# Attention with a gated feed-forward on one core: where the probabilities of the odd units are added up

## The edit

by_vector(kb) is never true any more, so that the additions of all key blocks are in ADD_P, GpSimd's list; ADD_V is empty, and so is VectorE's strand of additions. GpSimd's strand places the three further additions of a unit by the same table entry as its others (2.82 tiles behind the tile's scores, VectorE's was 4.38). Its wait on its own earlier additions is now worked out: an addition waits for the last of the four before it that touches the same heads of the same unit, instead of for the fourth before it.

```diff
 def by_vector(kb):
-    return kb >= 6
+    return kb >= 99


 ADD_P = [i for i in RING if T_TILES[i][0] in ADDED and not by_vector(T_TILES[i][1])]
...
+def added_before(tiles, k):
+
+    n, _, _, heads = T_TILES[tiles[k]]
+    return max((m + 1 for m in range(max(0, k - 4), k) if T_TILES[tiles[m]][0] == n and set(heads) & set(T_TILES[tiles[m]][3])), default=0)
...
                     yield at_t(i) + TM["add"][0]
                     a = acc[:, heads[0]:heads[-1] + 1, 512 - width:512]
                     ln.wait_ge(s_p, i + 1)
-                    ln.wait_ge(s_ap, k - 3)
+                    ln.wait_ge(s_ap, added_before(ADD_P, k))
                     ln.wait_ge(s_pv, units(n) + 1)
```

## The computation

```python
def reference(x, Wq, bq, Wk, bk, Wv, bv, Wo, bo, weights, scale, bias):   # x: (8, 1024, 512) f32
    xn = _layernorm(x, axis=-1)
    # attention: 16 heads of 32, q/k/v = xn @ W.T + b
    scores = jnp.einsum('bhid,bhjd->bhij', q, k) / jnp.sqrt(jnp.asarray(dk, x.dtype))
    im = jnp.arange(L) % 256
    scores = jnp.where(im[:, None] >= im[None, :], scores, -1e30)
    probs = jax.nn.softmax(scores, axis=-1)
    attn = jnp.einsum('bhij,bhjd->bhid', probs, v)
    s = jnp.einsum('bld,ed->ble', out, Wo) + bo
    # gate
    w = (weights >= 0.0).astype(x.dtype) * 2.0 - 1.0
    y = jnp.clip(jnp.einsum('bsi,oi->bso', xn, w) * scale + bias, -100.0, 100.0)
    return x + s * _silu(y)
```

## Where the time went without the edit

| | |
|---|---|
| median of three runs | 1709.85 us (1706.7 to 1710.97) |
| the profiled execution | 1710.87 us, span 1709.1 us |
| granted TensorE clock, mean | 0.98 |
| TensorE busy | 1613.0 us, 94% of the span |
| VectorE busy | 1246.1 us, 73% |
| ScalarE busy | 1220.7 us, 71% |
| GpSimd busy | 1141.3 us, 67% |
| the chain that ended last, share of the span | TensorE 64%, ScalarE 9%, VectorE 9%, issue 8%, GpSimd 5% |

### Its profile

The page is one execution under the profiler, slowest core; times in us unless marked ns, Lnnn a source line. Parts: engine busy times, 40 slices in busy tenths (PEclk is TensorE's granted clock), DMA queues, the critical chain, the costliest instruction groups (busy, mean ns, idle before and its releaser), DMA issues.

```text
span 1709.1 us, 34201 instructions
## 1 busy us (share of the span) xinstructions
PE 1613.0 (94%) x11788; PEld 687.7 (40%) x11788; DVE 1246.1 (73%) x1890; ACT 1220.7 (71%) x3141; POOL 1141.3 (67%) x1142
## 2 busy tenths in 40 slices
PE   7888999999999999998999989999999999999977
PEld 3333344433444344443444434443344434444323
DVE  6777676877777877786777967778676787668763
ACT  4577878667877777677776777866777767777752
POOL 0065557885577767775687755788557786677787
PEclk8898999999999999999999999999999999999989
DMA  6413222333123322243122532234312332222111
GB/s 177 137 31 83 63 50 61 86 98 86 44 60 94 94 64 51 69 106 81 45 55 78 114 74 51 52 82 111 79 42 63 98 78 57 51 63 76 45 50 50
DMA packets 184398, 126.01 MB, mean 74 GB/s; under 512 B 106177, under 2 KB 158657, under 8 KB 183777
## 3 DMA queue, kind: packets, MB, share of 16 engines
q1 hardware_dynamic: 183744, 123.44, 28.8%
q10 hardware_dynamic: 480, 0.39, 0.1%
HBM read 41.42 MB, written 17.04 MB: 34 GB/s over the span
## 4 chain that ended last, share of the span: by engine, by line
PE 64%; ACT 9%; DVE 9%; issue 8%; POOL 5%; SPq 3%; DMA 2%; POOLq 0%; ACTq 0%; DVEq 0%
PE pJ L552 25%; PE pO L775 12%; PE pJ L756 8%; POOL acc L1262 4%; SPq L1366 3%; PE pS L729 3%; ACT pS L891 3%; PE pJ L644 3%; ACT PT L872 3%; PE pJ L752 3%; PE pJ L648 2%; PE pJ L645 2%; DVE acc L1139 2%; PE pS L711 2%; DVE mx L1098 1%
## 5 line engine op out<-in xcount | busy, mean ns | idle before, releaser
L872 ACT ACTIVATE PT<-pJ 128x512 f32<-128x512 f32 (+1 forms) x1088 | 614.2, 578 | 337.0 <-PE pJ L756 323.4
L1262 POOL TENSOR_TENSOR acc<-acc,PT 128x512 f32<-128x512 f32 (+1 forms) x640 | 779.8, 1251 | 14.4 <-PE pO L775 12.1
L756 PE MATMUL pJ<-QK 97*128 97x512 f16 (+3 forms) x1280 | 383.7, 319 | 9.8 <-ACT acc L872 8.8
L1112 DVE TENSOR_REDUCE mx<-pS 128x3 f32<-128x1536 f32 (+3 forms) x256 | 368.2, 1449 | 0.0
L1098 DVE TENSOR_REDUCE mx<-pS 128x1 f32<-128x384 f32 (+3 forms) x352 | 222.4, 634 | 103.2 <-PE pS L712 101.5
L1108 DVE TENSOR_REDUCE mx<-pJ 128x1 f32<-128x512 f32 (+3 forms) x256 | 147.7, 587 | 185.4 <-PE pJ L729 131.1
L775 PE MATMUL pO<-PT,V 128*32 128x512 f32 (+3 forms) x2816 | 265.4, 489 | 7.2 <-ACT PT L872 6.9
L891 ACT ACTIVATE pS<-pS,a 128x384 f32<-128x384 f32 (+3 forms) x512 | 262.9, 516 | 1.5
L552 PE MATMUL pJ<-xT,wh_q 128*128 128x512 f16 x512 | 196.2, 394 | 3.4 <-DVE xT L1078 3.4
L552 PE MATMUL pJ<-xT,wh_k 128*128 128x512 f16 x512 | 193.0, 380 | 2.1 <-DVE U L1206 2.1
L552 PE MATMUL pJ<-wh_v,xT 128*128 128x512 f16 x512 | 193.7, 383 | 0.4 <-ACT V L852 0.4
(11 more groups left out here) (165 smaller groups left out, 2767.1 us busy)
## 6 DMA issues: line engine op xcount, KB each, us to landing
QK<-sg SPq DMA_DIRECT2D x762, 64.0 KB, 2.0
xs<-in_x SPq DMA_DIRECT2D x60, 256.0 KB, 3.1
xr<-in_x SPq DMA_DIRECT2D x58, 256.0 KB, 3.1
out<-xr SPq DMA_DIRECT2D x58, 256.0 KB, 2.5
QK<-aT SPq DMA_DIRECT2D x256, 1.0 KB, 1.7
rq<-moved SPq DMA_DIRECT2D x128, 2.0 KB, 1.8
QK<-in_x SPq DMA_DIRECT2D x8, 256.0 KB, 3.9
QK<-in_mqk SPq DMA_DIRECT2D x2, 512.0 KB, 10.3
```

The source lines that it names most:

```text
L756: ins = e.matmul(slot[:, to:to + 512 - q0], k4[0:97, j, kc], q4[0:97, j, q0:512], start=True, stop=True)
L872: e.activation(probabilities_at(i), bank("t", i)[:, 0:cols], ACT.Exp, scale=SS).then_inc(s_p, 1)
L1112: e.tensor_reduce(mx[:, 1, part, :].rearrange("p (j q) -> p j q", q=4)[:, 0:3, qi], pS[:, :, c0:c0 + w], AX.X, ALU.max).then_inc(s_m0, 1)
L1262: e.tensor_tensor(a, a, PT[:, RING_AT[i] % NPT, 0:width * len(heads)].rearrange("p (j q) -> p j q", j=len(heads)), ALU.add).then_inc(s_ap, 1)
```

## Timing with the edit

The kernel needs nearly the same time, 0.39% less.

| | before | after |
|---|---|---|
| median | 1708.98 us (10 runs, 1706.7 to 1714.54) | 1703.78 us (10 runs, 1699.14 to 1706.01) |
| ratio to before | | 0.9961, 95% interval 0.995 to 0.9973 |
| the profiled execution | 1710.87 us, span 1709.1 us | 1699.14 us, span 1697.2 us |

The kernel became faster, by 0.39% (6.7 us on the median of before by the ratio, 4.6 to 8.5 us). The execution that was profiled after the change is the fastest of its ten, so the two traces stand 11.7 us apart, more than the medians.

The account below looks back on a forecast made before the run. The prediction took TensorE, busy 94% of the span, to bound the kernel. It summed 1709.9 - 2 (VectorE's relief) + 3.5 (GpSimd's lateness) + 1.6 (the end) = 1713 us, range 1705 to 1724.

Parts of the forecast that it names:

- What VectorE gives back: -2 us: VectorE's waits for GpSimd, 14.3 us outside the last unit, plus its busy time; part reaches TensorE through the maxima: -2 us.
- GpSimd reaches the gates, results and low halves later: +3.5 us: In crowded units GpSimd's lateness makes in-order ScalarE wait longer for clipped Y and holds up exponentials: +3.5 us.
- The three new ones fit, the direct cost in the middle is about zero: Mid-kernel, three more GpSimd additions per odd unit take 3.75 us of 4.9 us free before the row sums: about zero.
- At the end three additions stand behind a result: +1.6 us: In the last unit, GpSimd's three further additions follow a 1.25 us result and end at 1697.2, against VectorE's 1695.61: +1.6 us.
- The way to the other side: VectorE's 75 us and head-of-line waits outweigh GpSimd's lateness, shortening TensorE's waits 8 to 10 us: about 1703 us; chance 0.14.

## Review

### Why the prediction was wrong

**What made the kernel faster.** The main cause is a wait, not work. Before the change VectorE's additions stood in its in-order queue for GpSimd's additions, and once in each of six batches the split of the next batch's rows stood behind them. The split started late, the DMA that transposes it ended late, ScalarE waited for that DMA (6.9 us in six waits) with exponentials behind it, and TensorE waited for the exponentials. Moving the additions to GpSimd removed the stop: 1.2 us of that wait was left, and the time fell to 0.9961 of before. With VectorE waiting again at the same places but adding nothing, the kernel took 1710.55 us, ratio 1.0013. With that wait in the second odd unit of each batch alone (8 units of 32) it took 1709.14 us, ratio 0.9997. And with all additions left on VectorE, but placed 2.6 tiles later in those eight units, it took 1703.0 us, ratio 0.9972, with 0.2 us of the wait for the DMA. In this last comparison neither engine's work changed, and the splits took as long as before: it shows that the standing still in front of the split cost 4.8 us (2.6 to 7.2 us). That is most of the net gain of 6.7 us, but about half of what the middle of the kernel gained: the 6.7 us and the 3.0 us that the end lost (below), 9.7 us. The rest is not settled (below).

**"What VectorE gives back: -2 us."** This is the step that failed most. The prediction had the right row, 24.4 us of standing still for GpSimd, 14.3 us of it outside the last unit, and then gave it and the busy time together 2 us, by looking at what TensorE reads from VectorE directly, the maxima. It did not ask what stood next in VectorE's order. The six stops of 2.17 to 2.58 us sum to 14.2 us, and placing the additions later in those units, so that the split passed ahead of two of the three, gained 4.8 us, about a third of it. The waits put back without the additions cost 0.0052 of the time in all units, 8.9 us (about 3 us either way), and 6.2 us in the eight units alone; what the other 24 add, 2.7 us, is within the intervals and stays open. These two figures hold more than the wait: VectorE's splits then ran beside GpSimd's further additions and took 5.8 us and 1.5 us longer in all than after the change.

**The busy time itself.** No run put VectorE's 75.2 us back cleanly: an instruction of the same size that waited for nobody ran against GpSimd and the kernel took 1726.12 us. What can be said is by difference: the kernel with the waits but without the additions took 1.0013 of before, and it also has the 3 us of loss at the end, so that the work's absence by itself is worth about 1 us, which is not told apart from nothing. But its splits took 8.0 us longer in all than before, which may hide some of what the work's absence gave.

**"GpSimd reaches the gates, results and low halves later: +3.5 us."** The traces show nothing of this cost. ScalarE's wait for GpSimd's clipped Y was 21.7 us before and 21.9 us after. With the 96 additions left out altogether the middle of the kernel (TensorE's matmuls 1000 to 11200 of 11788) took 1401.8 us against 1400.8 us with them. GpSimd was 67% busy before the change and, outside the end, had the slack that the next step counted. In the traces the term was zero; the times alone, which have 7.9 us (4.3 to 11.5 us) for the additions altogether, do not exclude 3.5 us.

**"The three new ones fit, the direct cost in the middle is about zero."** This was right. The three additions that GpSimd took over per odd unit were counted at 3.75 us against 4.9 us of slack before the row sums, and in the trace after the change only two row sums of 32, those of the last two odd units, wait for GpSimd:

```profile
1639.46 1.94 PE L701 MATMUL pJ<-acc,ones 128*32 128x512 f32 x8 [6.44 <-POOL acc L1268]
1683.52 1.06 PE L701 MATMUL pJ<-acc,ones 128*32 128x512 f32 x8 [1.48 <-POOL acc L1268]
```

**"At the end three additions stand behind a result: +1.6 us."** The mechanism was as forecast: seven additions, the result of 1.31 us, then three additions of 3.94 us. From the end of the seven to the row sums it was 3.5 us before and 5.1 us after, +1.6 us. But the unit ahead of the last was left out of the sum. Its row sums already waited for VectorE's additions:

```profile
1651.88 1.94 PE L695 MATMUL pJ<-acc,ones 128*32 128x512 f32 x8 [4.19 <-DVE acc L1139]
```

4.19 us became 6.44 us. Together the end (from matmul 11200 on) grew from 105.9 to 108.9 us. With the three additions of each unit left out on both engines it is 103.7 us. So this term was +3.0 us and not +1.6 us. The Trainium skill, "GPSIMD Engine Reference", section "4.1 Engine selection", has GpSimd about twice as slow as VectorE for elementwise operations with two inputs; the trace agrees, with a mean of 1251 ns for one addition on GpSimd (512 and 384 columns) against a median of 683 ns on VectorE (512 columns), and on this stretch of the path that is what is paid.

**The sum and the chances.** -2 + 3.5 + 1.6 gave +3 us. The measured change is -6.7 us by the ratio. Of the terms, GpSimd's lateness was nothing in the traces and the end +3.0 us, which leaves about -10 us for what VectorE gave back, a figure by difference, not of a run of its own. The way to the other side that the prediction named, head-of-line waits of VectorE outweighing GpSimd's lateness with 1703 us, is what happened (1703.78 us), and it had a chance of 0.14. It named VectorE's 75 us of work beside the waits; for the work no run shows a gain.

**Not settled.** Two things are open.

The first is the other half of the middle's gain. Between the traces before and after, the middle differs by 13.4 us. 7.2 us of it lie in six short stretches round ScalarE's six waits for the DMA, and there the kernel with later additions in eight units gained as much, 7.1 us. The 6.2 us outside these stretches it did not gain: that time was 1298.4 us before, 1299.4 us with the later additions, 1292.2 us after the change, 1296.7 us with the waits put back in all units and 1293.8 us with them in eight. VectorE's seven stops for exponentials (12.5 us before the change, and left as they are by the later additions) and its 75.2 us of work could each account for it. The waits put back in all units bring back 4.5 us of it, which points to the stops, but the longer splits are in that figure too, and no run separates them. TensorE's clock does not: in all five traces its half-clock stretches in the middle begin in one of the six stretches or at the end of one.

The clock has a part in the 7.2 us, though. The trace before shows TensorE at a granted clock of 0.5, the lower of its two levels (1.2 of 2.4 GHz), in four stretches of 3.4 us in the middle, the trace after in one. Three of the four begin about 6 us ahead of VectorE's stop in the same batch (at 579.3, 988.9 and 1395.1 us, with the stops from 585.5, 994.9 and 1401.2 us on), so that this stop is not their cause; the fourth, at 801.2 us, follows TensorE's wait of 2.22 us at 800.95 us. The three that the trace after lacks are worth at most 1.7 us each (an estimate: half of the 3.4 us). At another of the six stretches (matmuls 6700 to 6800, with the half clock at 988.9 us) the kernel before took 13.5 us and every other kernel 12.1 us, also the one with the waits put back, in which ScalarE waited 1.33 us for the DMA there. What is lost there thus goes with the clock and not with the wait.

For the stretch in which TensorE's wait at 800.95 us falls, the windows (length, then busy us of PE, PEld, DVE, ACT and POOL, the mean granted clock, DMA share, GB/s) are, before and then after:

```profile
800.00:810.00 10.00, 8.22 (x53) 3.31 (x53) 4.38 (x8) 8.30 (x25) 0.19 (x1) 0.83 0.39 94
```

```profile
800.00:810.00 10.00, 9.25 (x53) 2.99 (x53) 4.66 (x4) 7.23 (x16) 7.30 (x7) 1.00 0.43 95
```

With the waits put back in all units the trace had three stretches at half clock in the middle, with the waits in eight units one.

The second is the size of the loss. Leaving the 96 additions out was worth 7.9 us by the ratios and 5.2 us at the end by the traces, with nothing in the middle and 2.5 us in the start (up to matmul 1000), which varies by 5 us between kernels whose work is nearly the same there. The interval of the 7.9 us, about 4.3 to 11.5 us, holds the 5.2 us.

### What to carry to other kernels

Where an engine waits in order for another one, price the wait by what stands behind it in that engine's queue and by how far that reaches (here a split, a DMA of 4.9 us, and exponentials), not by whether the engine is busy or by who reads its results directly; the row to look for is a wait at the far end, here ScalarE's for a DMA. Work moved to a slower engine was free where that engine had slack before the consumer and was paid where the kernel drains, and there the last two odd units counted, not only the last. Before work is moved for such a wait, try moving it in its own engine's order at the places where it stops: 2.6 tiles later in eight units gained as much within the intervals (0.9972 against 0.9961), while the same shift in every odd unit but the last cost 2%.

### What the runs showed of the hardware

VectorE and GpSimd slowed each other where both worked from SBUF with two inputs. VectorE's addition of 128x512 f32, placed behind GpSimd's, had a median of 683 ns and a mean of 784 ns: 72 of the 96 ran beside no such instruction of GpSimd and took 674 to 909 ns, and the ten longest, 1311 to 1755 ns, all overlapped one. An instruction of the same size that waited for nobody overlapped GpSimd's in 86 of 96 cases and had a median of 1152 ns and a mean of 1253 ns. One of these took 14.35 us: it began at 1694.06 us, inside one of GpSimd's additions, and ended at 1708.41 us, while GpSimd ran 12 further instructions with two inputs back to back, at their usual 0.98 to 1.26 us each, and had begun a 13th. From 789.23 us on, beside eight additions of GpSimd, VectorE's three took 0.87 to 1.21 us each, so what held that one instruction up is not known. GpSimd lost less: its additions went from 1265 to 1297 ns, 26 us over 736 of them. That the old order made VectorE wait for GpSimd's additions also kept the two apart. The Trainium skill, "GPSIMD Engine Reference", section "1. Specifications", states that GpSimd shares its SBUF interfaces with VectorE and that they contend when VectorE's instruction has two SBUF inputs; these numbers agree with it.
